# First stacks of a sliding-window attention loaded in two halves of heads, with the compressed tokens split on another engine

## What was changed

Row 0's stacks and the first compressed and memory tokens' stacks are loaded in halves of eight heads, each with a semaphore of its own, so that unit 0 waits for the local half of heads 0 to 7, unit 1 for the global half, units 2 and 3 for the other halves. The first tokens' three bf16 parts are made on VectorE in place of GpSimd, and stored from ScalarE's queue. The second row's store moves behind the first loads on SP. The filling products go from 14, 8, 4, 16, 24 to 6, 6, 4, 10, 18. On TensorE the turning of the tokens goes ahead of that of the context; on VectorE the constants of the second token buffer go behind the first maxima.

```diff
--- before.py
+++ after.py
@@ -232,12 +232,17 @@
     x_t = a["x"].rearrange("b (n p) d -> p (b n) d", p=P)
 
 
-    def load_first_slots(queue, dst, scratch, parts, loaded, slots):
+    def load_first_heads(queue, f, dst, scratch, parts, loaded, slots):
         for s in slots:
-            queue.dma_start(dst[s:KS:SLOTS], scratch[parts[s]].rearrange("(h d) t -> d h t", d=HD))\
-                .then_inc(loaded[s % 3], 16)
+            queue.dma_start(dst[s:KS:SLOTS, f * HU:(f + 1) * HU, :],
+                            scratch[parts[s], f * P:(f + 1) * P, :].rearrange("(h d) t -> d h t", d=HD))\
+                .then_inc(loaded(s), 16)
 
     first_row = w_scr[0][:, :, 0:S]
+    first_qs, first_ks = qs[0][:, :, 0, :], ks[0][:, :, 0, :]
+    heads_of_row0 = lambda f: lambda s: row0_stacked[f]
+    heads_of_g = lambda f: lambda s: g_stacked[s % 3] if f else row0_stacked[2]
+    FIRST_HEADS, FIRST_GLOBAL = 2 * SLOTS * 16, SLOTS * 16
 
     def sync_program(sp):
 
@@ -260,20 +265,11 @@
             sp.dma_start(w_scr[0][:, :, r * S:(r + 1) * S].rearrange("c (k p) t -> p c k t", p=P), wp[:, :, :, r, :])\
                 .then_inc(stored, 16)
 
-        def stack_first_row():
-            sp.wait_ge(row0_stored, 16)
-            load_first_slots(sp, qs[0][:, :, 0, :], first_row, Q_PARTS, row0_stacked, range(SLOTS))
-            load_first_slots(sp, ks[0][:, :, 0, :], first_row, K_PARTS, row0_stacked, range(4, SLOTS))
-
         def stack_second_row():
             rows = w_scr[0][:, :, S:2 * S]
             sp.wait_ge(w_stored, 16)
             stack(qs[0][:, :, 1, :], rows, Q_PARTS, w_stacked, 0, False)
             stack(ks[0][:, :, 1, :], rows, K_PARTS, w_stacked, 32, True)
-
-        def load_first_g():
-            sp.wait_ge(g_stored, 16)
-            load_first_slots(sp, gs[0][:], g_scr[0], K_PARTS, g_stacked, range(3))
 
         def stack_w(p):
             i = p % 2
@@ -350,10 +346,15 @@
         for k in range(DT):
             sp.dma_start(gate_b[:, k:k + 1], a["gate_b"][k * P:(k + 1) * P].unsqueeze(1)).then_inc(rest_in, 16)
         store_first_pair(0, row0_stored)
-        stack_first_row()
+        sp.wait_ge(row0_stored, 16)
+        load_first_heads(sp, 0, first_qs, first_row, Q_PARTS, heads_of_row0(0), range(SLOTS))
+        load_first_heads(sp, 0, first_ks, first_row, K_PARTS, heads_of_row0(0), range(3, SLOTS))
+        load_first_heads(sp, 1, first_qs, first_row, Q_PARTS, heads_of_row0(1), range(SLOTS))
+        sp.wait_ge(g_stored, 16)
+        load_first_heads(sp, 0, gs[0], g_scr[0], K_PARTS, heads_of_g(0), range(3))
+        load_first_heads(sp, 1, first_ks, first_row, K_PARTS, heads_of_row0(1), range(4, SLOTS))
+        load_first_heads(sp, 1, gs[0], g_scr[0], K_PARTS, heads_of_g(1), range(3))
         store_first_pair(1, w_stored)
-        store_g(0)
-        load_first_g()
         sp.dma_start(gate_w[:], a["gate_w"].rearrange("(k p) o -> p k o", p=P)).then_inc(rest_in, 16)
         sp.dma_start(out_b[:], a["out_b"].unsqueeze(0).broadcast_to((P, D))).then_inc(rest_in, 16)
         sp.dma_start(out_w[:], a["out_w"].rearrange("(k p) o -> p k o", p=P)).then_inc(rest_in, 16)
@@ -480,7 +481,6 @@
         add_pos(1)
         split_w(1)
         deviations(2)
-        split_g(0)
         split_k(0)
         pool.wait_ge(dve_set, 5)
         values_of(0)
@@ -558,9 +558,8 @@
             n, kind, f = unit(s)
             p, r, U = b // R, b % R, UPR * b + s
             i = p % 2
-            if s == 0 and b == 0:
-                for loaded in row0_stacked:
-                    pe.wait_ge(loaded, 64)
+            if b == 0 and s in (0, 2):
+                pe.wait_ge(row0_stacked[f], FIRST_HEADS)
             elif s == 0:
                 for loaded in w_stacked:
                     pe.wait_ge(loaded, 64 * p + 64)
@@ -576,7 +575,9 @@
             n, kind, f = unit(s)
             p, r, U = b // R, b % R, UPR * b + s
             i = p % 2
-            if s == 1:
+            if b == 0 and s == 1:
+                pe.wait_ge(row0_stacked[2], FIRST_GLOBAL)
+            elif s == (1 if b else 3):
                 for loaded in g_stacked:
                     pe.wait_ge(loaded, 32 * p + 32)
             if U > 1:
@@ -702,9 +703,9 @@
                 pe.matmul(m.scores[1][:, 0, :], m.ident[:], m.ident[:], start=True, stop=True, skip_group_check=True)
 
         pe.wait_ge(first_in, N_FIRST)
-        keep_warm(14)
+        keep_warm(6)
         turn_w(0, m.misc)
-        keep_warm(8)
+        keep_warm(6)
         turn_w(1, side[1])
         keep_warm(4)
         pe.wait_ge(conv_in, N_CONV)
@@ -713,14 +714,14 @@
         mm.then_inc(mem_made, 1)
         for k in range(DT):
             compress(0, k)
+        turn_g(0)
         turn_c(0, whole_out)
-        turn_g(0)
         pe.wait_ge(kv_in, 2 * 16)
         keys_values(0, whole_out)
         pe.wait_ge(dve_set, 1)
-        keep_warm(16)
+        keep_warm(10)
         scores(0, 0)
-        keep_warm(24)
+        keep_warm(18)
         for b in range(NB + 1):
             p = b // R
             some, more, old, even, nxt = b < NB, b < NB - 1, b > 0, b % R == 0, b // R + 1 < NP
@@ -952,15 +953,19 @@
         act.copy(gT[:, :, G:2 * G], side[0][:, 0:DT * G].rearrange("p (k g) -> p k g", k=DT)).then_inc(mem_read, 1)
         act.wait_ge(mem_read, 1)
         act.wait_ge(row0_stored, 16)
-        load_first_slots(act, ks[0][:, :, 0, :], first_row, K_PARTS, row0_stacked, range(4))
-        copy_cT(0, whole_out)
+        load_first_heads(act, 0, first_ks, first_row, K_PARTS, heads_of_row0(0), range(3))
         copy_gT(0)
         first_g(0)
+        copy_cT(0, whole_out)
+        act.wait_ge(g_split, 3)
+        act.dma_start(g_scr[0].rearrange("c (k p) t -> p c k t", p=P), gp[:]).then_inc(g_stored, 16)
         act.wait_ge(pool_set, 9)
         copy_keys_values(0, whole_out)
         first_k(0)
+        load_first_heads(act, 1, first_ks, first_row, K_PARTS, heads_of_row0(1), range(4))
         act.wait_ge(g_stored, 16)
-        load_first_slots(act, gs[0][:], g_scr[0], K_PARTS, g_stacked, range(3, SLOTS))
+        load_first_heads(act, 0, gs[0], g_scr[0], K_PARTS, heads_of_g(0), range(3, SLOTS))
+        load_first_heads(act, 1, gs[0], g_scr[0], K_PARTS, heads_of_g(1), range(3, SLOTS))
         for b in range(NB + 1):
             some, old, even, nxt = b < NB, b > 0, b % R == 0, b // R + 1 < NP
             last = b // R == NP - 1
@@ -1137,6 +1142,19 @@
             dve.wait_ge(w_split, 2)
             dve.tensor_tensor(wp[:, 2, :, 0, :], rest[:], wp[:, 1, :, 0, :], ALU.subtract).then_inc(w_split, 1)
 
+        def ones_of_g(i):
+            dve.tensor_copy(gs[i][KS:, :, :].rearrange("j (f h) g -> j f h g", f=DT),
+                            m.ident[KS:KX_ROWS, KS:KX_ROWS].unsqueeze(1).unsqueeze(3).broadcast_to((HU, DT, HU, GK)))\
+                .then_inc(dve_set, 1)
+
+        def split_first_g():
+            dve.wait_ge(g_first, 1)
+            dve.tensor_tensor(grest[:], gT[:], gp[:, 0, :, :], ALU.subtract).then_inc(g_split, 1)
+            dve.wait_ge(g_split, 1)
+            dve.tensor_copy(gp[:, 1, :, :], grest[:]).then_inc(g_split, 1)
+            dve.wait_ge(g_split, 2)
+            dve.tensor_tensor(gp[:, 2, :, :], grest[:], gp[:, 1, :, :], ALU.subtract).then_inc(g_split, 1)
+
         normalise(0)
         apply_norm(0)
         add_first_pos()
@@ -1145,16 +1163,15 @@
         split_first_row()
         normalise(2)
         dve.tensor_scalar(m.neg_ident[:], m.ident[:], -1.0, None, ALU.mult).then_inc(dve_set, 1)
+        ones_of_g(0)
+        add_conv_bias(0)
+        split_first_g()
         dve.wait_ge(conv_in, N_CONV)
         dve.wait_ge(pool_set, 9)
         for i, g in enumerate((slice(G, P), slice(0, G))):
             dve.tensor_copy(vg[i][g, :, 0:HD], memory[g, :].rearrange("p (h d) -> p h d", d=HD)).then_inc(dve_set, 1)
-        add_conv_bias(0)
-        for i in range(2):
-            dve.tensor_copy(gs[i][KS:, :, :].rearrange("j (f h) g -> j f h g", f=DT),
-                            m.ident[KS:KX_ROWS, KS:KX_ROWS].unsqueeze(1).unsqueeze(3).broadcast_to((HU, DT, HU, GK)))\
-                .then_inc(dve_set, 1)
         maxima(0, 0)
+        ones_of_g(1)
         apply_norm(2)
         for b in range(NB + 1):
             some, more, old, even = b < NB, b < NB - 1, b > 0, b % R == 0
```

## The program it belongs to

```python
# x: (16, 256, 256); 16 heads of 16; S = 256, windows of 128, 64 compressed + 64 memory tokens
def attn(x, pos_emb, global_memory, conv_w, conv_b, gate_w, gate_b, out_w, out_b):
    x = x + pos_emb[:S][None]
    w = x.reshape(B, nW, 128, H, hd)
    local = softmax(einsum('bnqhd,bnkhd->bnhqk', w, w) * scale) @ w        # per head
    comp = conv1d(x, conv_w, stride 4) + conv_b                            # 64 tokens
    gt = concatenate([comp, global_memory], axis=1).reshape(B, 128, H, hd)
    glob = softmax(einsum('bshd,bghd->bhsg', x, gt) * scale) @ gt          # per head
    mix = sigmoid(concatenate([local, glob], -1) @ gate_w + gate_b)
    return (mix * local + (1 - mix) * glob) @ out_w + out_b

x = x + attn(layernorm(x), ...)          # stage 1
x = x + cross_attention(layernorm(x), ctx (16, 120, 256), mask, Wq, Wk, Wv, Wo)   # stage 2
x = x + top-2 of 8 experts, 256 -> 512 -> 256 with silu, on 4096 tokens           # stage 3
```

## The kernel as it stood

| what | value |
|---|---|
| median of 3 runs | 1165.69 us (1160.37 to 1165.78) |
| profiled execution | 1163.64 us, span 1161.8 us, granted clock 0.984 |
| busy over the span | PE 1075.0 us (93%), DVE 675.9 (58%), ACT 647.4 (56%), POOL 544.0 (47%) |
| PE busy, 0 to 15 us | 9.89 us, clock 1.00, DMA share 0.67 |
| PE busy, 15 to 29 us | 9.82 us, clock 1.00, DMA share 0.93 |
| PE busy, 29 to 37 us | 7.80 us, clock 0.79, DMA share 0.57 |
| PE busy, 37 to 46 us | 5.47 us, clock 1.00, DMA share 0.61 |
| PE busy, 46 to 53 us | 5.66 us, clock 0.54, DMA share 0.78 |
| PE busy, 53 to 70 us | 14.96 us, clock 0.99, DMA share 0.43 |

### Its profile

How to read it: one execution, slowest core, us unless ns; L and a number is a source line. 1 busy time by engine, 2 the same in 40 slices (tenths; PEclk the granted TensorE clock), 3 DMA queues, 4 the chain that set the end, 5 groups by cost and what they waited for, 6 DMA issues and landing times.

```text
span 1161.8 us, 28482 instructions
## 1 busy us (share of the span) xinstructions
PE 1075.0 (93%) x11049; PEld 919.5 (79%) x11049; DVE 675.9 (58%) x1341; ACT 647.4 (56%) x870; POOL 544.0 (47%) x646
## 2 busy tenths in 40 slices
PE   6799999999999987999999888899999999999995
PEld 6677777787777765777777766699999999999994
DVE  4488988889888876788788786322424222222221
ACT  2365656557565555777777664354445454445441
POOL 5445365353653322444565644256654444444442
PEclk9899999999999998999999999899999999999998
DMA  7564643736436333665657555664432322233221
GB/s 210 145 181 108 162 133 92 187 102 162 129 78 184 78 92 93 170 178 143 162 141 157 141 143 173 170 168 51 43 53 47 50 51 47 46 51 51 46 42 23
DMA packets 174563, 130.23 MB, mean 112 GB/s; under 512 B 60810, under 2 KB 162927, under 8 KB 174432
## 3 DMA queue, kind: packets, MB, share of 16 engines
q1 hardware_dynamic: 155280, 106.79, 34.6%
q0 software_dynamic: 15840, 18.77, 11.0%
q10 hardware_dynamic: 3312, 2.85, 0.8%
HBM read 88.29 MB, written 40.08 MB: 110 GB/s over the span
## 4 chain that ended last, share of the span: by engine, by line
PE 50%; DVE 3%; ACT 3%; another core or an unknown queue 3%; issue 2%; DMA 0%; ACTq 0%; POOLq 0%; DVEq 0%
PE ps_scores L1849 21%; PE ps_out L1867 10%; PE ps_turn L1712 4%; PE ps_out L1724 3%; PE ps_misc L1744 2%; PE ps_scores L1699 2%; PE ps_misc L1665 2%; PE ps_misc L1732 1%; PE ps_turn L1828 1%; PE ps_scores L1692 1%; PE ps_scores L1773 1%; PE ps_misc L1738 1%; ACT weights L2044 1%; DVE ps_scores L2383 1%
## 5 line engine op out<-in xcount | busy, mean ns | idle before, releaser
L1849 PEld LDWEIGHTS ps_scores<-xgT,weights 128*128 128x128 f32 x2272 | 265.4, 193 | 10.6 <-ACT xgT L2068 5.2
L1849 PE MATMUL ps_scores<-xgT,weights 128*128 128x128 f32 x2272 | 267.9, 276 | 5.4 <-ACT xgT L2068 3.9
L2355 DVE TENSOR_TENSOR gate<-ps_scores,silu 128x512 f32<-128x512 f32 x71 | 49.1, 692 | 251.4 <-ACT silu L2084 212.7
L915 ACT ACTIVATE weights<-ps_scores 128x1024 f32<-128x1024 f32 x128 | 126.9, 1024 | 78.7 <-PE ps_scores L608 63.4
L2084 ACT ACTIVATE silu<-ps_scores 128x512 f32<-128x512 f32 x71 | 42.4, 597 | 214.5 <-PE ps_scores L1849 181.2
L1867 PE MATMUL ps_out<-w2s,gate 128*128 x560 | 132.6, 380 | 0.8 <-DVE y L2361 0.8
L2077 ACT COPY weights<-weights 128x2048 f32 x68 | 129.9, 1911 | 0.4
L1867 PEld LDWEIGHTS ps_out<-w2s,gate 128*128 128x128 f32 x560 | 100.9, 190 | 12.0 <-issue 1.2
L1081 DVE TENSOR_REDUCE sa_rowmax<-ps_turn 128x8 bf16<-128x1024 f32 x64 | 77.8, 1215 | 36.5 <-PE ps_turn L585 36.5
L920 ACT CAST weights<-ps_scores 8x1024 bf16<-8x1024 f32 x64 | 64.3, 1005 | 56.6 <-PE ps_scores L599 56.6
L2036 ACT ACTIVATE weights<-ps_scores 128x960 f32<-128x960 f32 x63 | 61.4, 975 | 37.8 <-PE ps_scores L1699 28.6
(11 more groups left out here) (294 smaller groups left out, 2098.9 us busy)
## 6 DMA issues: line engine op xcount, KB each, us to landing
weights<-w_scr SPq DMA_DIRECT2D x60, 256.0 KB, 4.2
weights<-q_scr SPq DMA_DIRECT2D x96, 128.0 KB
ks<-w_scr SPq DMA_DIRECT2D x24, 256.0 KB, 3.6
weights<-k_scr SPq DMA_DIRECT2D x48, 120.0 KB
w_scr<-wp SPq DMA_DIRECT2D x7, 768.0 KB, 3.6
q_scr<-qp SPq DMA_DIRECT2D x14, 384.0 KB, 3.1
weights<-in_w1T SPq DMA_DIRECT2D x10, 512.0 KB
weights<-in_w3T SPq DMA_DIRECT2D x10, 512.0 KB
```

The costliest lines, as they stand in the source:

```text
L915: act.activation(probs[s % 2][:], m.scores[s % 2][:], ACT.Exp, scale=SCALE).then_inc(exped, 1)
L1849: mm = pe.matmul(h_ps[r % 2][:, j, c, :], weights[:, j, k, c * P:(c + 1) * P], xgT[r % 2][:, k, :], start=(k == 0), stop=(k == DT - 1))
```

## A guess before measuring

TensorE was taken as busy over the whole span, with two chains of waits setting the pace in the first 45 us. 1165.7 minus 1 to 3 us, less than 1 given back, gave 1163.5 us, range 1158.5 to 1167.0.

## On the chip

About level: a run takes 0.47% more time than it did.

The changed kernel took 1168.67 us in the median of 33 runs against 1163.77 for the kernel before on the same chips: a ratio of 1.0047, with a 95% interval of 1.0033 to 1.0061. It is some 5 to 7 us slower.

A forecast was written before the change was run, and what follows sets the result against it.

The forecast's parts named there:

- The global scores of row 0 come 4 to 5 us earlier: Unit 1's opening: split on VectorE, store on ScalarE's queue and half loads bring global scores from 36.72 to about 32 us.
- This is not the last wait: Before unit 3's maxima: VectorE, idle 4.64 us, still waits for row 3's norm, so most of the 4 to 5 us goes.
- 23 half loads at 0.5 to 0.6 us each on SP: SP's queue ahead of gate and projection weights: last weight load issued between 31 and 34 us, gate moves by 0 to 3.
- The gain of 1 to 3 us: Whole kernel: what remains of the time won at unit 1, taken off 1165.7 us.
- Fewer filling products and a longer gap give back less than 1 us: Kernel start: the granted clock may stay low for a stretch, costing less than 1 us of the gain.
- The strongest way to the other side: Row 0: 0.65 us half loads, SP waiting for the store, weights 3 us later, low clock: 1169 us; no separate chance.

## Looking back

### Why the prediction was wrong

**The cause of the loss.** The main cause is that 22 filling products were taken out (products of TensorE at the kernel's start whose result is not used). Side by side on one chip, the changed kernel took 1171.01 us, the changed kernel with the filling products of before and nothing else 1166.01, and the kernel before 1163.96. So they are worth 5.0 of the 7.1 us, with a spread of 1.4 to 9.6 us over the runs. With them the ratio to the kernel before falls from 1.0061 to 1.0016, whose interval (0.9996 to 1.0037) includes 1; measured at another time on the same chip it was 1.0013 (0.9986 to 1.0039).

**How it comes about, as far as it is shown.** Every run has its mean granted clock. With its two levels, 2.4 and 1.2 GHz, twice what is missing from 1, times the run's time, is the time at half clock. On that chip this is 46.5 us on average for the kernel before (29 runs), 55.6 for the changed kernel and 45.5 for the one with its fillers restored (12 runs each). The change adds 9.1 us at half clock, and the fillers take all of it back. As an estimate, a TensorE that is busy all through those 10.1 us would lose 5.1 us of work by it, which is the size of the 5.0 us measured.

In the profiles part of it has a place: the clock from 0 to 110 us is 0.95 before, 0.91 and 0.92 with the change, 0.94 and 0.95 with its fillers restored. It is not the gap of row 0: from 46 to 53 us the clock is 0.50 and 0.57 with the change, 0.56 and 0.54 with the fillers restored and 0.54 before. The place where they do differ is the third batch row (row 2). There the changed kernel's TensorE waits 1.91 and 1.98 us for the stacks of the compressed and memory tokens and has a clock of 0.91 from 80 to 100 us; before, it waits 0.81 at a clock of 1.00. The second exponential of row 2 begins 7.6 us behind the last one of row 1 in both profiles of the changed kernel, 5.4 before, and 4.5 and 5.7 with the fillers restored: on average 2.5 us of the 5.

The Trainium skill, "TensorE: Matmul & The Clock Gate", section "HAM oscillation — how this bites in real kernels", tells of a kernel whose TensorE waits for a DMA between short bursts, so that the clock falls and the next burst starts slow. The traces agree: the half clock stands behind the idle stretch from 40 us on (PE busy for 2.25 of 9 us, then a clock of 0.50) and behind the wait at row 2.

**Step by step.**

- *The global scores of row 0 come 4 to 5 us earlier.* Right: 32.44 against 36.72 us, and 31.00 in a second profile.
- *This is not the last wait; VectorE waits for the norm of row 3, which GpSimd makes behind the weights of the gate and the projection.* Right. VectorE's idle time there grew from 4.64 to 11.07 us (8.66 in the second profile). Of the 4.3 us won at unit 1, nothing is left at unit 3 in the first profile, where its exponential starts 2.1 us later than before; in the second, 1.5 of 5.7 us are left.
- *23 half loads at 0.5 to 0.6 us each on SP, so the weights are issued at 31 to 34 us, and this wait ends 0 to 3 us earlier.* Mis-sized. A half load holds SP as long as a whole one: 3 token halves of 48 KB took 1.90 us and 3 whole ones of 96 KB 1.87, and most single issues of row 0's halves of 64 KB took 0.60 us, as those of the whole ones of 128 KB did (0.61). With the gaps between issues and one issue of 2.20 us, the first 15 took 11.46 us, 0.76 each (10.46, 0.70 each, in the second profile). The last weight load was issued at 35.69 and 34.00, against 33.89, and VectorE went on at 47.64 and 43.79 against 45.41. The gain of 1 to 3 us is a spread around zero. Even with its filling products restored the kernel did not gain it: 1166.01 against 1163.96 us.
- *Fewer filling products and a longer gap give back less than 1 us.* This is the step that failed. The profile of before showed the clock at 0.54 from 46 to 53 us already, but the prediction gave no working for this term. The fillers are worth 5.0 us, and the time at half clock rises by 9.1 us.
- *The strongest way to the other side*, 1169 us by a late issue of the weights and a clock that stays low, is close to the 1168.67 that came. The measured ratio of 1.0047 is still within the 0.5% that had a chance of 0.83, but the range ended at 1167.0.

**What the late weights are worth** is less sure. Issued ahead of the last five half loads, with the filling products still few, they let VectorE go on at 41.28 and 41.55 us, and the kernel had a ratio of 1.0004 (0.9985 to 1.0023) on one chip and 1.0029 on another, where the unchanged order had 1.0061. So some 3 to 4 us of the loss may be regained there too, and these runs do not separate that from the 5.0 us of the fillers. The two repairs were not run together; their sum is more than the 7.1 us, so they would overlap.

Three results speak against the lateness of the weights itself as the main cause. Making the loads whole again while the fillers stayed few let VectorE go on at 43.23, sooner than before the change, and the kernel still had 1.0032 (1.0009 to 1.0054). With row 3's scale factors made ahead of the weights in both kernels, the changed one stayed 4.3 us behind, although in its profile the weights were used at 39.38 us and in the other at 41.71. And in the second profile of the changed kernel VectorE went on at 43.79, sooner than the 45.41 of before, in an execution of 1172.84 us.

**What stays open.** Why fewer products in the first 30 us make the wait at row 2 longer was not found, and two of six profiles of kernels with few of them do not have it. Some 2 to 3 of the 5 us lie behind 100 us and were not located: from the second exponential of row 2 to the end, two profiles of the changed kernel took 1070.8 and 1076.2 us, two with its fillers restored 1072.9 and 1067.1, so that single profiles differ as much as the kernels do. Whether the split on VectorE or the store from ScalarE's queue costs anything by itself was not tried. With the fillers restored, no more than 0.4% is left for it by the upper end of the interval.

### What to carry to other kernels

Before a prologue is made shorter, ask what its fast end runs into: here 4.3 us won at the first wait turned into a longer idle time at the next one, behind three loads that had been issued last. Splitting a load in two halved its bytes, not its issue time, so what stands later in the queue can pay for it. And products that compute nothing can be worth more than the time they take: removing 22 of them at the start cost this kernel 5 us. Test them alone before bundling them with another change.

### What the hardware showed that I had not expected

- A DMA with half the bytes holds the issuing engine as long: 0.63 us each for 3 loads of 48 KB (1.90 us) and 0.62 for 3 of 96 KB (1.87 us). The Trainium skill, "DMA: Bandwidth & Descriptors", section "Issuing engines are not separate DMA queues", calls the sequencer's time to initiate a DMA usually small relative to the DMA itself. Here it is not small: 23 issues held SP for 16.6 us (17.17 to 33.80), and a 64 KB half landed 2.4 us behind its issue (median), four times its issue time and no more.
- The same load of 256 KB, out_w, landed 4.7 to 6.8 us behind its issue in four executions of the changed kernel with few and with restored fillers. A wait read from one profile is known to about 2 us, more than the size of the effect that was argued from it.
- In all eleven profiles taken of the two kernels and their variants, a wait of 1.9 us or more for the stacks at row 2 (four of them) goes with a lowered clock from 80 to 100 us, and one of 1.5 us or less (seven) with 1.00.
